# Attention scores computed a second time with keys as rows, in place of shifting and transposing them

### Which function is being tuned?

```python
# x (32, 128, 256), ctx (32, 128, 192), float32; 16 heads of 16
q = layernorm(x) @ Wq + bq;  k = ctx @ Wk + bk;  v = ctx @ Wv + bv      # split in heads
attn = softmax(clip(q @ k.T * 16 ** -0.5, -1e4, 1e4))                   # per head, 128 x 128
x = x + (attn @ v) @ Wo + bo
x = x + ffn(layernorm(x))    # 8-bit fake quantised gate, up, down (704 wide), SiLU
```

### What does the change do?

The scores are computed twice. The first time, with queries as rows, they only serve the row maxima. The second time `ka` (keys) is the stationary and `qa` (queries times 4) the moving operand, so the result has keys as rows; in a spare row of each head's contraction `ka` holds -1 (made by GpSimd from `km`) and `qa` the clamped maximum, transposed by two TensorE transposes of `shifts`. Shifting and transposing of the scores fall away. The upper clamp of a maximum stays at 10,000, the lower is 60 - 10,000, and VectorE holds the exponentials above exp(-60) with a pass over `pT`, which now has two buffers. Projections run one step earlier, the value products one VectorE step later, the output product another step later. The loop over steps 20 to 25 is written out. GpSimd normalises with one tensor_scalar in place of two tensor_tensor. The loads of weights and their row maxima are placed in other steps.

```diff
 # TensorE
-            def turn_scores(b, m, w, name, at):
-                ...
-                wait(eng, s["dve_sub"], m.count(2, 1 + w // 2))
-                for j in range(4):
-                    mm = eng.transpose(bank[:, j * P:(j + 1) * P], sp[:, w, j * P:(j + 1) * P], ident[:, :])
+            def turn_shifts(b):
+                wait(eng, s["dve_m"], b.count())
+                for e in range(2):
+                    at = (P + 16) * e
+                    mm = eng.transpose(BANK_M[:, e * P:(e + 1) * P], shifts[:, at:at + P], ident[:, :])
+            def shifted_scores(b):
+                wait(eng, s["pool_ka"], b.count())
+                wait(eng, s["dve_qa"], b.count())
...
+                for c in range(KC):
+                    for e in range(2):
+                        for w, bank in enumerate(STRIPS):
+                            rows, j = slice(32 * w, 32 * w + 32), 2 * c + e
+                            mm = eng.matmul(bank[:, j * P:(j + 1) * P], ka[b.par][rows, c, e, :], qa[rows, c, e, :],
+                                            start=True, stop=True)
+                mm.then_inc(s["pe_st"], 1)
             def step(b):
-                scores(b)
-                turn_scores(b, b - 1, 2, "T2", "B")
-                turn_scores(b, b - 1, 3, "T3", "C")
-                project_keys(b)
-                project_queries(b)
-                project_values(b)
...
-                turn_rows(b)
-                project_out(b)
-                weigh(b)
-                turn_scores(b, b, 0, "T0", "C")
-                turn_scores(b, b, 1, "T1", "D")
+                turn_shifts(b)
+                project_out(b - 3)
+                turn_rows(b)
+                shifted_scores(b)
+                scores(b + 1)
+                weigh(b)
+                project_keys(b)
+                project_queries(b)
+                project_values(b)
 # ScalarE
             def step(b):
+                n = b + 2
...
+                        rows(n)
+                for w in range(4):
+                    negative(b, w)
+                exps(b, 0)
+                if n.there():
                     keys(n)
                     queries(n)
...
+                    values(b + 1)
+                exps(b, 1)
                 if b.i is None and b.c in SCALED:
                     scale_weights(*SCALED[b.c])
 # VectorE
-            def shift(b, half):
-                    ...
-                    eng.scalar_tensor_tensor(
-                        out=sp[:, ws, :].rearrange("p w (j t) -> p (w j) t", j=4),
-                        in0=ps_s[:, ws, :].rearrange("p w (j t) -> p (w j) t", j=4),
-                        scalar=-CLAMP, in1=m, op0=ALU.max, op1=ALU.subtract).then_inc(s["dve_sub"], 1)
+            def shifted_rows(b):
+                    wait(eng, s["pe_m"], b.count())
+                    for e in range(2):
+                        shift = BANK_M[:, e * P:(e + 1) * P].rearrange("p (o t) -> p o t", o=1).broadcast_to([P, KC, P])
+                        rows = eng.scalar_tensor_tensor(out=qa[:, :, e, :], in0=qT[b.par][:, :, :],
+                                                        scalar=own_rows[:, e:e + 1], in1=shift,
+                                                        op0=ALU.mult, op1=ALU.add)
+            def clip(b, half):
+                    wait(eng, s["act_exp"], b.count(2, half + 1))
+                    tiles = pT[b.par][:, 2 * half:2 * half + 2, :]
+                    eng.tensor_scalar(tiles, tiles, FLOOR, None, ALU.max).then_inc(s["dve_clip"], 1)
 # GpSimd
+            def spare_keys(n):
+                wait(eng, s["act_km"], n.count(2, 2))
+                wait(eng, s["pe_st"], (n - 2).count())
+                row = spare_row[:, :, :].rearrange("p c (e o) -> p c e o", o=1).broadcast_to([P, KC, 2, S])
+                eng.tensor_tensor(ka[n.par][:, :, :, :], km[n.par][:, :, :, :], row, ALU.add).then_inc(s["pool_ka"], 1)
```

More of the change, by code:

```diff
@@ L31 @@
 CLAMP = 10000.0
+LOW = 60.0
+FLOOR = math.exp(-LOW)
 QMAX = 127.0
@@ L88, in wait, with batch_steps @@
         eng.wait_ge(sem, value)
[L91 to L99, removed]
+def batch_steps(step):
+    for b in range(BEGIN, END):
         step(Ix(b))
@@ L194, in xattn_ffn @@
             km = [sba(f"km{k}", [P, KC, 2, S]) for k in range(2)]
+            ka = [sba(f"ka{k}", [P, KC, 2, S]) for k in range(2)]
+            qa = sba("qa", [P, KC, 2, S])
+            shifts = sba("shifts", [P, 2 * P + 16])
             vaug = [sba(f"vaug{k}", [P, H, 32]) for k in range(2)]
             mx = sba("mx", [P, 4, 4])
-            mc = sba("mc", [P, 4, 4])
-            sp = sba("sp", [P, 4, 512])
-            pT = sba("pT", [P, 4, 512])
+            pT = [sba(f"pT{k}", [P, 4, 512]) for k in range(2)]
             o32 = sba("o32", [P, H, 32])
@@ L238, in xattn_ffn @@
         TENANTS = {
[4 rows of a table removed]
[4 rows of a table added]
         }
+        BANK_M, BANK_XT, BANK_WO, BANK_SPARE = [ps_s[:, k, :] for k in range(4)]
         def head(w, j):
@@ L355, in step @@
                     load_ctx(b + 2)
+                if b.i is None and b.c == 0:
+                    gate_or_up_load(eng, w_up, wu_f, "wu_in")
+                if b.i is None and b.c == 1:
+                    load_wo()
+                if b.i is None and b.c == 2:
+                    down_load(eng)
             load_x(Ix(0))
@@ L360, in _ @@
             load_ctx(Ix(1))
-            load_x(Ix(2))
+            for b in (2, 3, 4):
+                load_x(Ix(b))
             gate_or_up_load(eng, w_gate, wg_f, "wg_in")
[L363 to L366, removed]
             load_x(Ix(5))
-            down_load(eng)
-            batch_steps(eng, step)
+            batch_steps(step)
             for g in range(NG):
@@ L446, in project_values, with turn_rows @@
             def project_values(b):
-                if not b.there():
+                n = b + 1
+                if not n.there():
                     return
-                tenant(b, "V", "C")
-                if b.i is None and b.c == 0:
+                tenant(b, "V", "D")
+                if n.i is None and n.c == 0:
                     eng.wait_ge(s["wv_in"], 32)
-                eng.matmul(BANK_C[:, 0:C], ctx[b.par][:, 0, :], wv[:, 0, :], start=True, stop=False)
-                eng.matmul(BANK_C[:, 0:C], ctx[b.par][0:CK2 + 1, 1, :], wv[0:CK2 + 1, 1, :],
+                eng.matmul(BANK_D[:, 0:C], ctx[n.par][:, 0, :], wv[:, 0, :], start=True, stop=False)
+                eng.matmul(BANK_D[:, 0:C], ctx[n.par][0:CK2 + 1, 1, :], wv[0:CK2 + 1, 1, :],
                            start=False, stop=True).then_inc(s["pe_v"], 1)
-            def turn_rows(b):
+            def turn_rows(b, bank=BANK_XT):
                 n = b + 2
@@ L483, in scores @@
                 wait(eng, s["act_q"], b.count())
-                wait(eng, s["dve_sub"], (b - 1).count(2, 2))
+                wait(eng, s["dve_qa"], (b - 1).count())
+                if (b + 1).there() and (b.i is not None or b.c > 0):
+                    wait(eng, s["act_xt"], (b + 1).count())
+                if (b - 4).there():
+                    wait(eng, s["dve_x1"], (b - 4).count())
                 for c in range(KC):
@@ L491, in scores @@
                 mm.then_inc(s["pe_s"], 1)
-            def turn_scores(b, m, w, name, at):
-                if not m.there():
+            def turn_shifts(b):
+                if not b.there():
                     return
-                tenant(b, name, at)
-                bank = {"B": BANK_B, "C": BANK_C, "D": BANK_D}[at]
-                wait(eng, s["dve_sub"], m.count(2, 1 + w // 2))
-                for j in range(4):
-                    mm = eng.transpose(bank[:, j * P:(j + 1) * P], sp[:, w, j * P:(j + 1) * P], ident[:, :])
-                mm.then_inc(s["pe_t"], 1)
+                wait(eng, s["dve_m"], b.count())
+                for e in range(2):
+                    at = (P + 16) * e
+                    mm = eng.transpose(BANK_M[:, e * P:(e + 1) * P], shifts[:, at:at + P], ident[:, :])
+                mm.then_inc(s["pe_m"], 1)
+            def shifted_scores(b):
+                if not b.there():
+                    return
+                wait(eng, s["pool_ka"], b.count())
+                wait(eng, s["dve_qa"], b.count())
+                if b.i is None and b.c == 0:
+                    eng.wait_ge(s["act_xt"], 2)
+                for w, bank in enumerate("ABCD"):
+                    tenant(b, f"T{w}", bank)
+                for c in range(KC):
[5 more added lines that the diff above has]
+                mm.then_inc(s["pe_st"], 1)
             def weigh(b):
@@ L508, in weigh, with weigh_tiles @@
                 wait(eng, s["act_v"], m.count())
-                wait(eng, s["act_exp"], m.count(2, 2))
-                weigh_tiles(m, range(4), [pT[:, w, :] for w in range(4)]).then_inc(s["pe_pv"], 1)
-            def weigh_tiles(m, tiles, source, bank=BANK_A[:, :]):
+                wait(eng, s["dve_clip"], m.count(2, 2))
```

(178 more changed lines are left out.)

211 lines of the change are left out of this document (77 added, 134 removed), and 8 rows, old and new, of the table TENANTS.

### Where does the old version spend its time?

How to read it: one execution, slowest core, us unless ns; L and a number is a source line. 1 busy time by engine, 2 the same in 40 slices (tenths; PEclk the granted TensorE clock), 3 DMA queues, 4 the chain that set the end, 5 groups by cost and what they waited for, 6 DMA issues and landing times.

```text
span 364.6 us, 9816 instructions
## 1 busy us (share of the span) xinstructions
PE 345.1 (95%) x3409; PEld 257.0 (70%) x3415; DVE 332.3 (91%) x597; ACT 279.9 (77%) x528; POOL 195.4 (54%) x354
## 2 busy tenths in 40 slices
PE   6899999999999999999999999999978999987995
PEld 4678888878887887887888888888744434343553
DVE  2689999999999999999999999999985899998997
ACT  3488876898778977888876778776687999948980
POOL 4633666665566665555666665563241656730341
PEclk9999999999999999999999999999999999998999
DMA  7911011110001110000011100000000000000444
GB/s 217 294 45 29 28 31 33 40 29 27 27 27 33 36 41 25 27 28 27 28 32 31 37 11 14 13 13 13 1 3 0 2 0 2 0 1 3 144 146 173
DMA packets 19750, 15.57 MB, mean 43 GB/s; under 512 B 2426, under 2 KB 19452, under 8 KB 19708
## 3 DMA queue, kind: packets, MB, share of 16 engines
q1 hardware_dynamic: 18704, 14.16, 12.6%
q10 hardware_dynamic: 1004, 0.86, 0.8%
HBM read 10.82 MB, written 4.19 MB: 41 GB/s over the span
## 4 chain that ended last, share of the span: by engine, by line
PE 42%; DVE 35%; issue 9%; ACT 8%; DMA 3%; POOL 1%; DVEq 1%; SPq 0%; POOLq 0%; ACTq 0%
DVE mx L1013 12%; PE ps_g L500 8%; DVE sp L1028 7%; PE ps_s L488 4%; PE ps_g L518 4%; PE ps_g L475 4%; PE ps_g L442 3%; DVE o L1080 3%; ACT Hb L870 3%; DMA X<-in_x 3%; PE ps_g L704 2%; PE ps_s L704 2%; PE ps_g L643 2%; DVE X L1130 2%; DVE stats L1140 2%
## 5 line engine op out<-in xcount | busy, mean ns | idle before, releaser
L727 ACT ACTIVATE pT<-ps_g 128x512 f32<-128x512 f32 x124 | 67.3, 594 | 47.5 <-PE ps_g L500 47.4
L1013 DVE TENSOR_REDUCE mx<-ps_s 128x16 f32<-128x2048 f32 x32 | 73.2, 2287 | 5.0 <-PE ps_s L488 3.4
L1028 DVE SCALAR_TENSOR_TENSOR sp<-ps_s,mc 128x1024 f32<-128x1024 f32 x64 | 74.2, 1198 | 0.1
L500 PE MATMUL ps_g<-consts_sb,sp 128*128 128x128 f32 x496 | 67.7, 279 | 1.1 <-DVE sp L1028 1.1
L733 ACT ACTIVATE pT<-pT 128x1024 f32<-128x1024 f32 x62 | 65.6, 1058 | 1.9
L500 PEld LDWEIGHTS ps_g<-consts_sb,sp 128*128 128x128 f32 x496 | 53.3, 141 | 17.4 <-issue 17.0
L931 POOL TENSOR_TENSOR vareps<-mv,eps_sb 128x1 f32<-128x1 f32 x32 | 6.1, 190 | 73.6 <-DVE mv L1105 73.6
L997 POOL TENSOR_TENSOR Hb<-Hb,upc 128x512 f32<-128x512 f32 x23 | 29.0, 1274 | 23.3 <-ACT upc L876 14.5
L488 PE MATMUL ps_s<-km,qT 32*128 32x256 f32 x512 | 36.7, 400 | 0.1
L475 PE MATMUL ps_g<-wo,attnT 128*128 128x256 f32 x124 | 33.0, 389 | 1.4 <-DVE attnT L1089 1.1
L518 PE MATMUL ps_g<-pT,vaug 128*32 128x128 f32 x992 | 33.7, 276 | 0.6 <-ACT xhT L783 0.6
(11 more groups left out here) (188 smaller groups left out, 737.1 us busy)
## 6 DMA issues: line engine op xcount, KB each, us to landing
X<-in_x SPq DMA_DIRECT2D x32, 128.0 KB, 2.3
out<-y SPq DMA_DIRECT2D x15, 256.0 KB, 2.2
ctx<-in_ctxT SPq DMA_DIRECT2D x32, 64.0 KB, 1.8
ctx<-in_ctxT SPq DMA_DIRECT2D x32, 32.0 KB, 2.0
wd_f<-in_w_down SPq DMA_DIRECT2D x1, 704.0 KB, 4.2
wg_f<-in_w_gate SPq DMA_DIRECT2D x1, 640.0 KB, 5.3
wu_f<-in_w_up SPq DMA_DIRECT2D x1, 640.0 KB, 5.9
wq<-in_Wq ACTq DMA_DIRECT2D x1, 256.0 KB, 4.0
```

Of the source, the lines that this page charges most:

```text
L500: mm = eng.transpose(bank[:, j * P:(j + 1) * P], sp[:, w, j * P:(j + 1) * P], ident[:, :])
L727: eng.activation(pT[:, w, :], bank[:, :], ACT.Relu, scale=-1.0).then_inc(s["act_neg"], 1)
L1013: eng.tensor_reduce(mx[:, :, :], ps_s[:, :, :].rearrange("p w (j t) -> p w j t", j=4), AX.X, ALU.max).then_inc(s["dve_max"], 1)
L1028: eng.scalar_tensor_tensor(out=sp[:, ws, :].rearrange("p w (j t) -> p (w j) t", j=4), in0=ps_s[:, ws, :].rearrange("p w (j t) -> p (w j) t ...
```

### What were the times without the change?

| | |
|---|---|
| median of three runs | 367.04 us (366.81 to 367.17) |
| the profiled execution | 366.41 us, span 364.6 us |
| busy share of the span | TensorE 95%, VectorE 91%, ScalarE 77%, GpSimd 54% |
| the chain that ended last | PE 42%, DVE 35%, issue 9%, ACT 8% |
| row maxima, 128x2048 (L1013) | 32 of 2,287 ns |
| residual add, 128x256 (L1130) | 29 of 407 ns |
| Relu of a transposed bank, 128x512 (L727) | 124 of 594 ns |
| Exp, 128x1024 (L733) | 62 of 1,058 ns |

### What did the forecast say?

TensorE was taken to bound the attention part, with VectorE nearly as full. A gain of 0.4 us over 31 steps, 12 us, less 3 for weight-scaling steps and nothing from the ends, came to 358 us, range 350 to 367.

### What happened to the run time?

New time over old: 0.9716, so faster.

The changed kernel takes 357.72 us (median, 355.81 to 358.92); the kernel before, run beside it, takes 367.11. The ratio is 0.9716, with a 95% interval of 0.9638 to 0.9793. The profiled executions spread the 8.7 us of span like this; the marks are the starts of instructions on VectorE, the last of them the diagonal matrix with which the maximum over all of the normalised rows is spread.

The account below looks back on a forecast made before the run.

Parts of the forecast that it names:

- TensorE sets the pace, VectorE is nearly as full.: Attention part: TensorE has no idle time in its step; VectorE is nearly as full, with two shift passes of 1.20 us.
- The 7.77 us: Attention part: length of a step from one `scores` to the next (248.34 to 256.11), TensorE without idle time.
- The forecast of 0.4 us a step: Attention part: what comes through of a net 0.5 us a step off TensorE; over 31 steps, 12 us.
- TensorE loses 0.5 us a step, the second scores being put at 1.2.: Attention step: about 2.0 us of transposes go; transposes of maxima (0.25) and second scores (1.2, up to 1.5) come.
- The clips take 0.7 us each, so VectorE saves 0.2.: Attention step: VectorE loses 2.40 us of shift, gains two products (0.4 each) and two clips (0.7 each).
- The rival, clips at the shift's rate and 377 us: Attention step: clips take 1.1 us each, VectorE needs 8.1 to 8.2 us, giving 377 us; slower had chance 0.13.
- The steps in which ScalarE scales weights lose part.: Attention part: six steps with about 1.6 us of weight scaling on ScalarE lose part of their gain, 3 us.
- 9 us in the body and nothing at the ends.: Attention steps gain 12 us less 3; the ends gain nothing, with shorter tail stages but one more batch in flight.

### Why the time came out where it was forecast, and which step was wrong

**The main cause.** The kernel before had two walls of almost the same height in the attention part. TensorE's instructions, back to back, hold 7.87 us a step. VectorE's hold 7.47, with the row maximum of a weight 7.78, and with the further weight work of about every third step 8.30, which is 7.95 in the mean of such three steps. The change lowers both. Relief of TensorE alone (half of the transposes left out) gave 1.8 us of 366.2, relief of VectorE alone (half of the shift left out) 1.6, and both together 14.7 (of 366.8). In the change TensorE's floor falls to 7.13 us, measured by leaving the clips out, and VectorE's to 7.23, measured by leaving out half of the second scores. So VectorE is the higher wall after the change, by 0.1 us. The 31 steps of the attention part then took 11.4 us less, as much as VectorE's busy time in them fell (234.2 to 222.7 us), while TensorE's fell by 19.7 (242.5 to 222.8). Of the 11.4 us, 8.7 were left at the end.

**"TensorE sets the pace, VectorE is nearly as full."** This is the step that failed. It was read from one step near the end of the attention part (248 to 256 us), where the weights are done with and TensorE indeed led. In steps 4 to 18 VectorE led, by about 0.1 us in the mean: with half of the transposes gone, nearly all of these steps kept their lengths to a hundredth of a microsecond. TensorE's idle time was near zero in both kinds of steps, so it could not tell them apart. The 7.77 us were low, too: at that point there are no more rows of a later batch to transpose, which hold 0.22 us. Had the change only unloaded TensorE, the gain would have been about 2 us, as in the run with half of the transposes. The forecast of 0.4 us a step also did not follow from its own terms: with VectorE nearly as full and only 0.2 us less to do, a step could not fall by 0.4. That it fell by 0.37 in the mean is in part because 3.8 us of VectorE's busy time now stand outside these 31 steps; in all it lost only 7.6. So the meeting of the two figures is luck.

**TensorE loses 0.5 us a step, the second scores being put at 1.2.** Mis-sized: they hold 0.97 us from start to start, and TensorE's floor falls by 0.74 (7.87 to 7.13). That the plain steps stop at 7.23 comes from VectorE; the rest of the steps of 7.38 is a short wait of VectorE for the output product, which went when TensorE lost half of the second scores.

**The clips take 0.7 us each, so VectorE saves 0.2.** Right: 0.694 us for 1,024 elements, against 1.198 of the shift pass with the same count, and VectorE's floor falls by 0.24 (7.47 to 7.23). This term, small as it looks, was the one that decided the plain steps. The rival, clips at the shift's rate and 377 us, did not come. The Trainium skill, VectorE: DVE Perf Modes, "The perf-mode tier table (the rule you actually need)", has float32 `tensor_scalar` in SBUF at twice the base rate; the trace agrees.

**The steps in which ScalarE scales weights lose part.** Right in kind, the price of 3 us not separated. The scaling is 1.29 us, where 1.6 had been put; TensorE's scores wait for the rows that ScalarE copies after it (timeline after; the first two rows ScalarE, the third TensorE):

```profile
83.92 1.29 ACT L813 ACTIVATE wg_i<-wg_f,winv 128x256 int16<-128x256 f32 x3
85.12 0.35 ACT L783 COPY xhT<-ps_s 128x256 f32<-128x256 f32 x1
85.73 1.15 PE L499 MATMUL ps_s<-km,qT 32*128 32x256 f32 x16 [0.66 <-ACT xhT L783]
```

These scores start 8.08 us after those before them, and 8.07 with the clips left out, where a plain step is 7.13; in the kernel before it was 7.87. The longest steps of VectorE are others: those from batch 3, 9 and 13 on took 9.01, 8.29 and 8.88 us after the change, against 8.08, 8.30 and 7.93 before, and VectorE has weight work of its own at their ends, 0.97 us of constants in the first (40.68 to 41.65) and 1.34 us for the scale of the down weights in the last (117.60 to 118.94). The forecast had no term for VectorE's weight work. The change places eight of its 18 weight maxima in steps 0 and 1, in the first of which VectorE waits 2.31 us; put back to one a step, the kernel took 359.7 us, one to three microseconds more, the intervals of the two overlapping. Writing the loop out was worth nothing by itself in the kernel before (366.30 against 366.83), as TensorE holds the steps at 7.87 us there. In the changed kernel, where VectorE leads, it was not tried; the loop had cost VectorE 2.7 us of gaps between its own instructions.

**9 us in the body and nothing at the ends.** The body gave 11.4 us, the start 1.4; the stretch after the last maxima gave back 3.15 and the rest 0.99. So 358 was met by two misses that cancel, and the two are in part one: of VectorE's busy time that the body lost, 2.6 us stand in the stretch after it (14.85 us before, 17.43 after), where more of the last batches is left to do. The longer stretch has one more residual add and one more row statistic in it, since the output product runs a step later. It also has TensorE's filler matmuls ahead of the transposed maxima, for which VectorE waits (timeline after; the first two rows TensorE, the third VectorE):

```profile
246.59 1.67 PE L400 MATMUL ps_g<-wg_q 128*128 128x512 bf16 x7
248.10 0.38 PE L510 MATMUL ps_s<-consts_sb,shifts 128*128 128x128 f32 x2
...
248.52 0.87 DVE L1038 SCALAR_TENSOR_TENSOR qa<-qT,own_rows,ps_s 128x256 f32<-128x256 f32 x2 [0.53 <-PE ps_s L510]
```

How the 3.15 us divide was not tried; with the clips left out the stretch was as long, 19.2 us, so they are not the only thing that holds it.

### What carries over to other kernels?

When two engines are each over 90% busy, idle time before an instruction does not say which holds the step: cut a part of the work of each alone and of both, and compare the single steps, not only the sum. A change that moves work off one full engine is worth only the distance to the next wall, so price what it does to the second engine as carefully as its headline. Read the step from several places; a step with side work can have another wall than a plain one.

### What did the runs show of the hardware that was not expected?

**GpSimd is held up by VectorE's clips.** The power of one element a partition on GpSimd, which in the step runs while VectorE clips, took 0.544 us before. After the change it takes 1.037 us in the mean, and 0.550 with the clips left out. In one step it runs from 191.02 to 192.25 us, and the clips from 190.92 to 192.21. The groups, first of the changed kernel, then of the same without clips:

```profile
L956 POOL TENSOR_TENSOR rstd<-vareps,minus_half 128x1 f32<-128x1 f32 x30 | 31.1, 1037 | 0.1
```

```profile
L956 POOL TENSOR_TENSOR rstd<-vareps,minus_half 128x1 f32<-128x1 f32 x30 | 16.5, 550 | 0.1
```

By the Trainium skill, SBUF — State Buffer, "SBUF: two separate sides", VectorE in a mode that uses two ports and GpSimd share a pair of ports under an exclusive lock; these numbers agree. In the waits from 60 to 220 us no other engine waits for GpSimd, so nothing shows that it cost time here.

**One GpSimd tensor_scalar is no faster than two tensor_tensor.** Subtracting and scaling 128x256 took 0.609 and 0.613 us as two instructions before, and 1.246 us as one (the normalisation into `Z`, the clips left out).

**TensorE's clock fell at the end of the attention part, but not in every run.** After the change TensorE sits idle for 3.27 us before the product that spreads the maximum (1.57 before), and the granted clock over the next stretch is 0.50, its level of 1.2 GHz, where it was 1.00, 2.4 GHz, before. Windows after (window, its length, busy time of PE, PEld, DVE, ACT, POOL with counts, granted clock, DMA share, GB/s):

```profile
262.00:263.90 1.90, 0.00 (x0) 0.00 (x0) 1.57 (x4) 0.00 (x0) 0.13 (x1) 0.91 0.00 0
263.90:265.80 1.90, 1.81 (x5) 0.99 (x6) 0.90 (x4) 0.23 (x1) 0.00 (x0) 0.50 0.00 0
265.80:268.30 2.50, 1.89 (x13) 0.95 (x12) 1.35 (x6) 1.31 (x3) 0.00 (x0) 0.76 0.00 0
```

From `spread_diag` to the first gate matmul it is 3.98 us before (273.25 to 277.23) and 4.71 after (263.56 to 268.27): 0.73 of the 0.99 us that the last part lost. The changed kernel with the weight maxima one a step has the same gap, 3.28 us, but the granted clock stays at 1.00 after it, and the stretch takes 4.03 us (264.83 to 268.86). So 0.68 of the 0.73 us go with the clock, and the length of the gap alone does not decide it. With the clips, or half of the second scores, left out, the gaps are 3.33 and 3.26 us, the clock falls to 0.50 a little later, and the stretch takes 4.45 and 4.49 us.
